# A start without filler products: weight rounding moved to ScalarE, scales computed in single steps

**Profile.** One profiled execution on the slowest core, in us unless ns is written; L12 is line 12 of the kernel. 1 busy time (PEld: TensorE's weight loads), 2 busy tenths in 40 slices (PEclk: granted clock), 3 DMA queues, 4 the chain that ended last, 5 costly groups with the idle time before them and its releaser, 6 DMA issues.

```text
span 478.4 us, 8244 instructions
## 1 busy us (share of the span) xinstructions
PE 456.1 (95%) x2660; PEld 261.7 (55%) x2660; DVE 420.9 (88%) x1238; ACT 409.4 (86%) x725; POOL 247.9 (52%) x266
## 2 busy tenths in 40 slices
PE   7968999999999999999999999999999999999994
PEld 6736455555555555555545555555545555544463
DVE  5999999999898989989898999989989898778476
ACT  3736999899898989999999999989898899889984
POOL 4662445573816446484636457474544539253524
PEclk9997999999999999999999999999999999999998
DMA  8001040010211020020311111010200003010101
GB/s 305 26 3 23 1 68 1 7 39 2 66 45 24 0 67 1 24 44 1 46 45 23 45 21 46 23 25 0 67 22 19 5 2 45 1 45 0 23 24 66
DMA packets 22699, 16.03 MB, mean 34 GB/s; under 512 B 17664, under 2 KB 17920, under 8 KB 22656
## 3 DMA queue, kind: packets, MB, share of 16 engines
q1 hardware_dynamic: 22656, 15.48, 12.9%
HBM read 7.09 MB, written 4.19 MB: 24 GB/s over the span
## 4 chain that ended last, share of the span: by engine, by line
PE 70%; DVE 16%; ACT 8%; POOL 2%; issue 2%; POOLq 0%; ACTq 0%
PE hid_bank L367 37%; PE hid_bank L298 8%; PE score_bank L298 6%; PE score_bank L367 4%; PE score_bank L325 3%; DVE row_max L2063 3%; DVE hA L2102 2%; PE score_bank L303 2%; PE score_bank L338 2%; PE score_bank L340 2%; PE score_bank L339 2%; DVE hB_lo L2113 2%; PE hid_bank L309 2%; ACT hC L1379 1%; DVE hA_lo L2108 1%
## 5 line engine op out<-in xcount | busy, mean ns | idle before, releaser
L367 PE MATMUL hid_bank<-hA_hi,h_hi 128*128 128x512 f16 x256 | 97.6, 381 | 1.5 <-DVE hA L2102 1.5
L2747 POOL TENSOR_TENSOR hC_lo<-hC,hC_hi 128x512 fp32r<-128x512 f32 x60 | 75.4, 1277 | 44.0 <-ACT hC_hi L1383 43.9
L367 PE MATMUL hid_bank<-hA_lo,h_hi 128*128 128x512 f16 x256 | 97.0, 379 | 0.0
L367 PE MATMUL hid_bank<-hB_hi,h_hi 128*128 128x512 f16 x240 | 91.1, 380 | 2.0 <-DVE hB_lo L2113 1.9
L367 PE MATMUL hid_bank<-hB_lo,h_hi 128*128 128x512 f16 x240 | 90.9, 379 | 0.0
L298 PE MATMUL hid_bank<-x2T,g_hi 128*128 128x512 f16 x256 | 65.0, 381 | 1.4 <-DVE hA L2102 1.2
L2113 DVE SCALAR_TENSOR_TENSOR hB_lo<-hB,b_scale,hB_hi 128x512 f16<-128x512 f32 x64 | 52.5, 853 | 6.7 <-ACT hB_hi L1375 6.1
L2102 DVE SCALAR_TENSOR_TENSOR hA<-hid_bank,s_scaled,gate 128x512 f32<-128x512 f32 x64 | 47.1, 744 | 10.4 <-ACT gate L1359 10.3
L1379 ACT ACTIVATE hC<-hid_bank,sh_scaled 128x512 f32<-128x512 f32 x60 | 41.0, 689 | 17.1 <-PE hid_bank L367 17.0
L1416 ACT ACT_TABLE_LOAD x42 | 53.9, 1283 | 1.4 <-PEq L2939 0.7
L1341 ACT ACTIVATE exps<-score_bank 128x512 f32<-128x512 f32 x64 | 39.6, 619 | 13.6 <-PE score_bank L325 13.4
(11 more groups left out here) (128 smaller groups left out, 1091.7 us busy)
## 6 DMA issues: line engine op xcount, KB each, us to landing
x_in<-x_dram SPq DMA_DIRECT2D x16, 256.0 KB, 3.0
out_dram<-y_out SPq DMA_DIRECT2D x15, 256.0 KB, 2.3
w_raw<-weights_dram SPq DMA_DIRECT2D x5, 512.0 KB, 6.5
w_raw<-weights_dram SPq DMA_DIRECT2D x1, 256.0 KB, 5.5
x2T<-x_split SPq DMA_TRANSPOSE x16, 3.1
out_dram<-y_out SPq DMA_DIRECT2D x2, 128.0 KB, 1.7
columns<-columns_dram SPq DMA_DIRECT2D x1, 9.5 KB, 2.4
```

The costliest lines, as they stand in the source:

```text
L367: mm = nc.tensor.matmul(bank[:, :], lhs, rhs, start=(k == order[0] and n == 0), stop=(k == order[-1] and n == len(pairs) - 1))
L2747: nc.gpsimd.tensor_tensor(hC_lo[:, m, :], hC[:, m, :], hC_hi[:, m, :].bitcast(f32), ALU.subtract).then_inc(hC_lo_ready[m], 1)
```

**Starting point.**

- time, median of 3: 480.49 us
- time of the profiled execution: 480.81 us
- its span: 478.4 us
- PE busy: 456.1 us (95%), 2660 products
- DVE busy: 420.9 us (88%)
- ACT busy: 409.4 us (86%)
- POOL busy: 247.9 us (52%)
- mean granted TensorE clock: 0.989

**Computes.**

```python
def attn(x, w_lhs, w_rhs):
    scores = einsum('nsd,ntd->nst', x * w_lhs, x * w_rhs)
    return einsum('nst,ntd->nsd', softmax(scores, axis=2), x)

def ffn(x):
    h = silu(tlin(x, w1, s1)) * tlin(x, w2, s2)      # 128 -> 512, "gated"
    h = gelu(tlin(h, h1_w, h1_s))                    # 512 -> 512, layer 1
    h = gelu(tlin(h, h2_w, h2_s))                    # 512 -> 512, layer 2
    return tlin(h, w3, s3)                           # 512 -> 128, layer 3

x = x + layernorm(attn(layernorm(x)))
x = x + layernorm(ffn(layernorm(x)))
```

**Patch.**

`keep_warm` and all its calls go. VectorE's roundings of the parts of H1 and H2 (parts 1 to 4, 1024 columns each) become calls on ScalarE. The computation of the scales is cut into single steps, with other work between them. The order of calls near the start and near the end is another on every engine; in between (blocks 3 to 12) it is nearly unchanged.

```diff
 # TensorE
-            def keep_warm(count):
-
-                for n in range(count):
-                    nc.tensor.matmul(hid_bank[3][:, :], minus_ones[:, :], hC_lo[:, 0, :], start=True, stop=True)
...
             def start():
-                keep_warm(16)
                 turn_x(0)
-                keep_warm(11)
+                scores(0, 3)
                 scores(0, 0)
-                scores(0, 3)
+                scores(0, 1)
                 scores(0, 2)
-                scores(0, 1)
-                keep_warm(7)
+                shift(0, 1)
                 shift(0, 3)
-                shift(0, 1)
+                shift(0, 2)
                 shift(0, 0)
-                shift(0, 2)
-                keep_warm(8)
+                turn_maxima()
...
                     pe.wait_ge(exp_done[3], 2)
                     turn_x(2)
-                    keep_warm(3)
 # ScalarE
+            def round_weights(c):
+                part = WEIGHT_PARTS[c]
+                act.wait_ge(w_loaded[c], 16)
+                out = w3_hi[:, :] if c == 5 else h_hi[:, part.start - H1:part.stop - H1]
+                nc.scalar.copy(out, w_raw[:, part]).then_inc(w_ready[c], 1)
...
                 middle_gated()
+                round_weights(2)
                 softmax(1, 3)
 # VectorE, scales
-            def scale_A():
-
+            def limit_A():
                 dve.wait_ge(maxima_spread, 1)
...
+            def bound_A():
                 dve.wait_ge(max_w_ready, 2)
...
+            def inverse_A():
                 dve.wait_ge(a_bound_ready, 1)
...
+            def scale_A():
                 dve.wait_ge(a_inverse_ready, 1)
 # VectorE, start
-                round_weights(2)
                 largest_weight(0)
...
-                round_weights(4)
...
-                round_weights(1)
...
-                round_weights(3)
+                bound_A()
+                inverse_A()
                 normalize_x1(0)
+                limit_B()
+                scale_A()
                 normalize_x(2)
                 low_x2(0)
-                scale_A()
                 low_e(1, 3)
                 low_e(1, 0)
+                bound_B()
+                inverse_B()
+                scale_B()
                 low_e(1, 1)
-                scale_B()
                 low_e(1, 2)
```

More of the change, by code:

```diff
@@ L246, in _ @@
             turn_x2(0)
-            turn_x2(1)
             load_x(4)
             load_x(5)
+            turn_x2(1)
             turn_x2(2)
@@ L283, in _ @@
             turn_x2(14)
+            turn_x2(15)
             store(11)
-            turn_x2(15)
             store(12)
@@ L453, in start @@
                 pe.wait_ge(exp_done[1], 1)
+                attend(0, 3)
                 attend(0, 0)
-                turn_maxima()
-                attend(0, 3)
                 attend(0, 1)
                 attend(0, 2)
-                keep_warm(8)
+                spread_maxima()
                 gather_low()
-                scores(1, 3)
                 pe.wait_ge(exp_done[2], 1)
                 scores(1, 2)
-                spread_maxima()
+                scores(1, 3)
+                pe.wait_ge(att_n_ready, 1)
+                scores(1, 1)
                 pe.wait_ge(att_n_ready, 1)
                 scores(1, 0)
-                pe.wait_ge(att_n_ready, 1)
-                scores(1, 1)
             def main(general):
@@ L488, in ramp @@
                     gated(general, 0, 0)
+                    gated(general, 0, 1)
                     scores(2, 3)
-                    gated(general, 0, 1)
                     pe.wait_ge(exp_done[2], 2)
@@ L509, in ramp @@
+                    shift(2, 3)
+                    shift(2, 0)
                     shift(2, 2)
                     shift(2, 1)
-                    shift(2, 0)
-                    shift(2, 3)
+                    layer1(general, 0, 1, 1)
+                    layer1(general, 0, 0, 1)
                     layer1(general, 0, 1, 2)
+                    layer1(general, 0, 3, 2)
+                    layer1(general, 0, 2, 1)
+                    layer1(general, 0, 1, 3)
                     layer1(general, 0, 2, 2)
-                    layer1(general, 0, 3, 1)
@@ L527, in ramp @@
+                    layer1(general, 0, 0, 2)
+                    layer1(general, 0, 0, 3)
+                    layer1(general, 0, 2, 3)
+                    layer1(general, 0, 3, 3)
                     attend(2, 1)
+                    layer1(general, 0, 3, 1)
                     attend(2, 3)
+                    attend(2, 2)
+                    pe.wait_ge(gelu1_done[0], 1)
+                    layer2(general, 0, 0, 1)
+                    pe.wait_ge(gelu1_done[3], 1)
+                    layer2(general, 0, 3, 1)
@@ L541, in ramp @@
-                    layer2(general, 0, 0, 1)
-                    layer2(general, 0, 3, 1)
-                    layer2(general, 0, 0, 2)
                     pe.wait_ge(gelu1_done[2], 1)
                     layer2(general, 0, 2, 1)
+                    pe.wait_ge(gelu1_done[1], 1)
+                    layer2(general, 0, 1, 0)
+                    layer2(general, 0, 3, 0)
+                    layer2(general, 0, 3, 3)
                     layer2(general, 0, 3, 2)
+                    layer2(general, 0, 0, 2)
@@ L547, in ramp @@
+                    layer2(general, 0, 0, 3)
+                    layer2(general, 0, 0, 0)
+                    layer2(general, 0, 2, 3)
                     layer2(general, 0, 2, 0)
                     layer2(general, 0, 2, 2)
-                    layer2(general, 0, 2, 3)
+                    layer2(general, 0, 1, 1)
+                    layer2(general, 0, 1, 3)
                     layer2(general, 0, 1, 2)
-                    layer2(general, 0, 1, 1)
-                    layer2(general, 0, 1, 0)
@@ L562, in ramp @@
                     pe.wait_ge(exp_done[2], 3)
+                    layer3(general, 0, 0)
                     layer3(general, 0, 3)
-                    layer3(general, 0, 0)
-                    layer3(general, 0, 2)
                     pe.wait_ge(gated_done[0], 2)
                     gated(general, 1, 2)
-                    layer3(general, 0, 1)
+                    layer3(general, 0, 2)
                     pe.wait_ge(gated_done[1], 2)
                     gated(general, 1, 3)
+                    layer3(general, 0, 1)
                     pe.wait_ge(att_n_ready, 3)
                     scores(3, 1)
+                    pe.wait_ge(gated_done[2], 2)
+                    layer1(general, 1, 1, 0)
                     pe.wait_ge(yT_ready, 1)
@@ L1182, in finish @@
                     layer1(general, N - 2, 2, 0)
+                    layer1(general, N - 2, 1, 1)
+                    pe.wait_ge(gated_done[3], N - 1)
+                    layer1(general, N - 2, 3, 0)
                     layer1(general, N - 2, 0, 1)
-                    layer1(general, N - 2, 1, 1)
                     layer1(general, N - 2, 1, 3)
+                    layer1(general, N - 2, 1, 2)
+                    layer1(general, N - 2, 3, 2)
                     layer1(general, N - 2, 0, 3)
-                    layer1(general, N - 2, 1, 2)
                     layer1(general, N - 2, 0, 2)
-                    pe.wait_ge(gated_done[3], N - 1)
                     layer1(general, N - 2, 3, 1)
+                    layer1(general, N - 2, 3, 3)
                     layer1(general, N - 2, 2, 1)
@@ L1193, in finish @@
                     layer1(general, N - 2, 2, 2)
-                    layer1(general, N - 2, 3, 2)
-                    layer1(general, N - 2, 3, 3)
                     layer3(general, N - 3, 2)
-                    layer1(general, N - 2, 3, 0)
+                    pe.wait_ge(gelu1_done[3], N - 1)
+                    layer2(general, N - 2, 3, 1)
                     pe.wait_ge(gelu1_done[1], N - 1)
                     layer2(general, N - 2, 1, 1)
+                    pe.wait_ge(gelu1_done[0], N - 1)
+                    layer2(general, N - 2, 0, 1)
+                    layer2(general, N - 2, 1, 3)
+                    layer2(general, N - 2, 0, 3)
                     layer2(general, N - 2, 1, 0)
-                    pe.wait_ge(gelu1_done[0], N - 1)
+                    layer2(general, N - 2, 1, 2)
+                    layer2(general, N - 2, 0, 2)
                     layer2(general, N - 2, 0, 0)
-                    layer2(general, N - 2, 0, 2)
-                    layer2(general, N - 2, 1, 2)
-                    layer2(general, N - 2, 0, 1)
-                    layer2(general, N - 2, 0, 3)
-                    pe.wait_ge(gelu1_done[3], N - 1)
+                    pe.wait_ge(gelu1_done[2], N - 1)
+                    layer2(general, N - 2, 2, 3)
+                    layer2(general, N - 2, 3, 0)
                     layer2(general, N - 2, 3, 2)
-                    layer2(general, N - 2, 3, 0)
-                    layer2(general, N - 2, 1, 3)
                     layer2(general, N - 2, 3, 3)
-                    pe.wait_ge(gelu1_done[2], N - 1)
```

(238 more changed lines are left out.)

124 lines of the change are left out of this document (45 added, 79 removed).

**Effect.** New time over old: 1.0114, so slower.

The changed kernel takes 485.43 us, the median of four runs (484.55 to 486.43); the kernel before 480.41 us beside it. The ratio is 1.0114, with a 95% interval of 1.0089 to 1.014: about 5 us slower.

What follows compares the result with a forecast made beforehand. VectorE was to bound the first 45 us, with hand-overs to other engines, then TensorE. From 480.5 us, 2.5 removed, 3.9 added and 1.0 hidden gave about 481 us; predicted 481.0 us, range 477.5 to 485.5.

Steps and rivals of the forecast that it cites:

- the likeliest case: Whole kernel: a time within 0.5% of the kernel before, no change that matters; chance 0.50.
- scores at the half clock: First block: score products slowed without fillers; 1.4 us counted of the extra 2.8 us, as row maxima run behind them.
- shifts and attention products: First block, after its scores: about 1 us added at the half clock.
- a first turn that no longer waits for fillers: Start of first block: about 1.3 us back without sixteen fillers, less 0.64 us for four transposes at half clock.
- 1.5 us more for its scores: Second block: its twelve score products at the half clock add 1.5 us.
- a weight rounding taken off VectorE: VectorE's part of the chain: one rounding of 0.60 us removed; the other three run beside waits.
- GpSimd's inverse roots: Before the second block's softmax: they hide up to 1 us of the 3.9 us added.
- the three fillers on the path: Ahead of the second block's attention products: removing three fillers gives back 1.28 us.
- Single steps for the scales: Computation of the scales: single steps only spread the same small operations, about zero.
- ScalarE's roundings: ScalarE can take the weight roundings, since it idles for 7.92 us before the second softmax.
- The reordered end: Reordered calls at the kernel's end: worth nothing on balance.
- The way named for a slower end: Half clock beyond 42 us slows block 0's gated products and first layer: some 4 us more, 485 us; slower: 0.28.

**Why the prediction was wrong.**

The prediction said 481 us and no change that matters; the kernel takes 485.43 us, 1.14% more. The range up to 485.5 us just held the time, but by luck: its upper end came from a way that did not happen (last point below), and the likeliest case was wrong.

The main cause is the missing fillers, the products by `keep_warm` that nothing reads. With all 55 put back into the changed kernel, and nothing else undone, it took 480.09 us, a ratio of 1.0003 to the kernel before; with the fillers alone taken out of the kernel before it took 485.6 us. They act through TensorE's clock: in three stretches of 5 us from 20 to 35 us the granted clock is 0.66, 0.81 and 0.51 without them in the changed kernel, and 1.00, 1.00 and 0.91 with them. A score product then costs 0.43 us (1.2 GHz) instead of 0.23 us (2.4 GHz), and an attention product of 128 columns 0.11 instead of 0.06 us.

The Trainium skill, page "TensorE: Matmul & The Clock Gate", section "Part 1: The HAM clock gate", puts it so: "the default state is throttled, and activity releases the throttle." The trace agrees: the first four transposes, after 7.5 us without a product, run at the half rate (1.10 us against 0.45 us in the kernel before), and the clock rises during the first block's scores.

Point by point, from the traces before and after. A block's attention is twelve score products, four shifts (products that subtract the row maxima from the scores), the softmax and the attention products:

- First block: the prediction counted 1.4 us for scores at the half clock, 1 us for shifts and attention products, less 0.66 us for a first turn that no longer waits for fillers: 1.7 us more. Measured 2.35 us (attention ends at 25.84 instead of 23.49 us). The turn did come earlier, at 7.47 instead of 8.36 us, but only 0.3 us of that reached the first score (11.37 against 11.68 us). From there to the shift 1.2 us were lost, and 1.46 us in the attention products; the shifts ran at the full clock (1.21 us for four, against 1.20 us), and the clock rose within the scores, at about 14.4 us. This part was about right in sum, though not in each piece.
- Second block up to its shift: the prediction let it come out even, with 1.5 us more for its scores, 0.6 us back for a weight rounding taken off VectorE, and up to 1 us hidden behind GpSimd's inverse roots. Here it failed. The stretch from the end of the first block's attention to the shift grew by 2.36 us, from 10.20 to 12.56 us. The scores themselves were priced about right: from the first to the last start they took 4.84 instead of 3.40 us, 1.44 us more. All twelve ran at the half clock, from 29.04 to about 34.5 us, after TensorE had waited 2.5 us for ScalarE's last test of the weights for low bits; with eight fillers put into that wait and nothing else changed they ran at the full clock, and the kernel took 482.95 us. What was to come back did not come. The rounding that ScalarE was to take for nothing stands on the chain ahead of that test with 1.07 us, and the first score comes 3.20 instead of 2.91 us after the first block's attention. GpSimd hid nothing: it stood idle for 3.81 us itself, waiting for norms that VectorE could compute only behind the late scores.
- Within that stretch, between the last score and the shift: the prediction had no term here, and 0.63 us more went by. TensorE begins the shift 1.88 us after the last diagonal of the maxima is done, against about 0.35 us in the kernel before. This wait is TensorE's branch between the two versions of the program, with the read of the bit count ahead of it: with both left out, the shift followed the last diagonal by 0.15 us. The kernel took 485.98 us even so, so that what the branch is worth in the end stays open.
- From that shift to the end of the second block's attention: the prediction gave 1.28 us back, the three fillers on the path. The stretch grew by 1.34 us instead, from 9.33 to 10.67 us: 0.76 us ahead of the first attention product and 0.58 us in these products, more of which ran at the half clock. The place of the fillers was taken at once by VectorE's low parts of the second norm's values (`x_split`) and of the exponentials (`e_lo`), which became slow: the changed list has GpSimd's low part of the gated weights run beside them.

With all fillers back in the changed kernel the same slowness is there. Timelines of VectorE and GpSimd in that kernel:

```profile
35.00 1.11 DVE L2030 TENSOR_TENSOR x_split<-x2n,x_split 128x512 f16<-128x512 f32 x1
36.03 4.15 DVE L2030 TENSOR_TENSOR e_lo<-exps,e_hi 128x512 f16<-128x512 f32 x2
...
40.62 1.28 DVE L2030 TENSOR_TENSOR e_lo<-exps,e_hi 128x512 f16<-128x512 f32 x2
```

```profile
35.53 2.58 POOL L2787 TENSOR_TENSOR g_lo<-x,g_mid 128x1024 bf16<-128x1024 f32 x1
38.07 1.57 POOL L2761 TENSOR_TENSOR xn_lo<-xn,xn_hi 128x512 f16<-128x512 f32 x1
```

Two subtractions take 4.15 us while GpSimd is in these two, and the next two, with GpSimd idle, 1.28 us; in the kernel before three took 1.89 us, with GpSimd's low part of the gated weights at 29.77 us, out of the way. The Trainium skill, page "SBUF — State Buffer", section "Who interferes with whom", says that a VectorE instruction with two SBUF inputs contends with a GpSimd instruction that reads SBUF; the trace agrees with these durations. No run moved the operation alone, so what it costs in the end is not shown.

- Single steps for the scales and ScalarE's roundings: the prediction gave them 0.6 us and otherwise nothing. With the fillers back in it, the changed kernel stands at 1.0003 of the kernel before (0.9988 to 1.0019), so gains and losses of the new lists cancel there.
- The reordered end: counted as nothing, and the distance between the two traces is 5.76 us at 240 us and 6.2 us at the end; it gave nothing back.
- The way named for a slower end, 485 us by a half clock on the gated products and first layer of block 0, had the right time but the wrong place: the half clock came back from 45.2 to 48.6 us, but the gated products and first layer ran at the full clock (1.00 from 50 to 55 us). The loss lay before them, in the attention of the first two blocks.

So the step that failed was not the price of the half clock but what the prediction set against it. The half clock was to add 3.9 us; the scores of both blocks and the attention products of the first added about 4.1 us (1.2, 1.44 and 1.46). Against that stood 3.5 us, 2.5 us for removed work and 1 us hidden behind GpSimd in the second block. Only 0.3 us of it showed, and 2.3 us more came up in the second block (0.29, 0.63 and 1.34 us): 6.05 us at the end of its attention. At the half clock the second block does not absorb what the first loses. In the kernel before with its fillers alone taken out, the first block's attention ended 3.78 us later and the second's 4.82 us later. With the fillers in place the chain of work lay on VectorE there, and TensorE's scores had room beside it; at the half clock nine of the scores are the chain themselves, with 4.06 us.

**What to carry to other kernels.**

Products that nothing reads can be worth their place when TensorE waits often: ask what the next real products cost at the other clock, and follow them to the end of the chain, before counting the fillers' own microseconds as a gain. When an engine slows down, take no slack from the old trace: VectorE and GpSimd were busy there because TensorE fed them in time. Look for a delay behind the slowed step, such as a branch, that other work covered before and that can now show.

**What the runs showed of the hardware that was not expected.**

The moment at which the clock rises in the first block's scores differs between executions of the same list up to there. In the changed kernel it rose at about 14.4 us, with eight fillers added only later, ahead of the second block's scores, at about 15.2 us, and with the branch between the two versions left out, which also comes later, not at all in these scores; the first block's attention ended at 25.84, 26.21 and 27.76 us. A change of a microsecond or two is therefore hard to see in a start without fillers.

An idle time like the branch's can come later than the branch. In the changed kernel it stands ahead of the second block's four shifts, which follow the branch directly (1.88 us); with eight fillers before the second block's scores, two shifts got through first, and 1.79 us of idle time came between the second and the third. That this is the branch too was not tested: no run had these fillers and no branch.

The profile's clock column read 1.00 from 5 to 20 us in the changed kernel, while the four transposes and the first seven score products there ran at the half rate (1.10 us for the transposes, 0.43 us from score to score). In such a place the distance of two starts tells the clock.
